# Query, key and value projections as three rounded products, with one buffer of transposed tokens

### What is the reference?

```python
xn = _layer_norm(x, norm1_w, norm1_b)
# ... padded and cut into windows of 14 x 14 tokens
qkv = win.reshape(Bn, N, D) @ qkv_w + qkv_b          # D = 384, output 3 * 384
attn = jnp.einsum('bqc,bkc->bqk', q * scale, k) + rel_h + rel_w
out = jnp.einsum('bqk,bkc->bqc', jax.nn.softmax(attn), v) @ proj_w + proj_b
x = shortcut + out
x = x + (gelu(layer_norm(x) @ fc1_w + fc1_b) @ fc2_w + fc2_b)
# then _L1_conv_ref: Hartley transform, two small layers of blocks, the inverse
```

### What was edited?

The weights are split once at the start into a rounded high part (ScalarE) and the remainder (VectorE), and so is each transposed token tile. Each projection adds three products per 128 channels: high by high, high by low, low by high. A tile's full f32 values pass through one small buffer `xT` of 128 tokens, whose next use waits for the subtraction. The high and low tokens have one buffer each and no parity. The values are kept for two groups instead of a whole image, the value staging `vst` shares memory with `qst`, and the raw weights lie in `attnT` at the start. The order of tasks and the `place(...)` lists are changed with it.

```diff
--- before.py
+++ after.py
@@ -89,7 +89,7 @@
 PIECES = [(0, 2 * KEYS), (2 * KEYS, 2 * KEYS), (NF, TOK - NF)]
 VGROUPS = [(0, 4), (4, 8), (8, 12), (12, 13)]
 FIRST_BANK = [2, 3, 4, 5, 6, 7, 0, 1, 2, 3, 4, 5, 6, 7, 0]
-TASKS = ["q0", "q1", "q2", "k0", "h0", "h1", "k1", "t0", "w0", "w1", "t1", "x0", "x1", "x2", "x3"]
+TASKS = ["q0", "q1", "q2", "k0", "h0", "h1", "k1", "t0", "t1", "w0", "w1", "x0", "x1", "x2", "x3"]
 NTASK = len(TASKS)
 
 
@@ -156,16 +156,16 @@
         BESIDE[u].append((kind, ahead, g, n))
 
 
-place("aggregate", 1, 0, [5])
-place("transpose", 1, 0, [9, 10, 12, 12, 14, 15, 16, 20, 22, 23])
-place("project", 0, 1, [0, 1, 2, 2, 3, 3, 3, 4, 5, 5, 6, 7, 7, 7, 8])
-place("project", 0, 2, [8, 9, 10, 11, 13, 14, 15, 16, 16, 16, 18, 19, 20, 21, 21])
-place("project", 1, 0, [24, 24, 25, 25, 28, 29, 29, 29, 29, 29, 30, 31, 31, 32, 32])
-place("out", -1, 0, [13, 17, 17, 19, 22, 26, 27, 29])
-place("spread", 1, 0, [0, 0, 0, 0, 3, 3, 3, 4, 4, 4])
-place("normalise", 1, 0, [8, 8, 8, 9, 9, 9, 10, 11, 12, 12])
-INVERSE_AT = 6
-RESIDUAL = {23: (0, 0), 24: (0, 1), 25: (0, 2), 26: (0, 3), 0: (-1, 4), 1: (-1, 5), 2: (-1, 6), 3: (-1, 7)}
+place("aggregate", 1, 0, [6])
+place("transpose", 1, 0, [17, 19, 19, 22, 22, 22, 22, 22, 22, 23])
+place("project", 0, 1, [0, 0, 1, 2, 2, 3, 4, 5, 6, 6, 6, 7, 8, 8, 9])
+place("project", 0, 2, [9, 10, 11, 12, 13, 14, 14, 15, 16, 17, 18, 20, 21, 21, 21])
+place("project", 1, 0, [24, 24, 25, 26, 26, 28, 28, 28, 29, 29, 29, 31, 31, 32, 32])
+place("out", -1, 0, [10, 11, 18, 20, 23, 27, 29, 30])
+place("spread", 1, 0, [0, 1, 1, 1, 1, 3, 4, 5, 5, 5])
+place("normalise", 1, 0, [9, 9, 9, 9, 9, 9, 10, 11, 12, 12])
+INVERSE_AT = 7
+RESIDUAL = {24: (0, 0), 25: (0, 1), 26: (0, 2), 27: (0, 3), 1: (-1, 4), 2: (-1, 5), 3: (-1, 6), 4: (-1, 7)}
 LEAD = NU
 BANKED = ("out", "project", "transpose")
 ORDER = [(u, n) for u in range(NU) for n, w in enumerate(BESIDE[u]) if w[0] in BANKED]
@@ -210,7 +210,10 @@
         def sem(name):
             return ctx.enter_context(nc.semaphore("a_" + name))
 
-        wqkv = sb("wqkv", [P, CC, 3 * D])
+        def rounded(name, shape):
+            return ctx.enter_context(nc.sbuf_tensor(name, shape, F32R))
+
+        w_hi, w_lo = rounded("w_hi", [P, CC, 3 * D]), rounded("w_lo", [P, CC, 3 * D])
         wproj = sb("wproj", [P, CC, D])
         qkb = sb("qkb", [P, 2 * NG])
         vb = sb("vb", [P, CC])
@@ -218,16 +221,18 @@
         lnp = sb("lnp", [P, 2, CC])
         relw = sb("relw", [P, 2, WS, HD])
         ident = sb("ident", [P, P])
-        xT = sb("xT", [P, 2, CC, TOK])
+        xT_hi, xT_lo = rounded("xT_hi", [P, CC, TOK]), rounded("xT_lo", [P, CC, TOK])
+        xT = sb("xT", [P, CC, P])
         kaug = sb("kaug", [P, NG, 2, NWIN, KEYS])
         qaug = sb("qaug", [P, 2, 2, TOK])
         attnT = sb("attnT", [P, 2, CC, TOK])
-        v = sb("v", [KCH, NV, D])
+        v = sb("v", [KCH, 2, NV, P])
         xin = sb("xin", [P, NTL, D])
         xr = sb("xr", [P, NT, D])
         qstd = sb("qstd", [P, TOK])
         hrow = sb("hrow", [P, TOK])
-        qst, kst, wst, vst = (sb(n, [P, TOK]) for n in ("qst", "kst", "wst", "vst"))
+        qst, kst, wst = (sb(n, [P, TOK]) for n in ("qst", "kst", "wst"))
+        vst = qst
         kb = sb("kb", [P, NG])
         prob = sb("prob", [P, 3, GH, KEYS])
         probT = sb("probT", [KCH, 2, 2, 4 * KCH])
@@ -244,7 +249,8 @@
         weights_loaded, small_loaded, zeroed = sem("wload"), sem("small"), sem("zero")
         xin_loaded, xr_loaded = sem("xin"), [sem(f"xr{h}") for h in range(2)]
         stats1, aggr1, var1_eps, rstd1_ready, xh_ready = sem("bn1"), sem("ag1"), sem("var1"), sem("rstd1"), sem("xh")
-        xhT_done, xnT_ready = sem("lnT"), sem("xnt")
+        xhT_done, xnT_ready, xT_hi_ready, xT_lo_ready = sem("lnT"), sem("xnt"), sem("xnh"), sem("xnl")
+        w_hi_ready, w_lo_ready = sem("wh"), sem("wl")
         proj_done, q_plain, q_ready, v_ready, kb_ready = sem("proj"), sem("qstd"), sem("qev"), sem("vev"), sem("kb")
         k0_ready, k1_ready = sem("kev0"), sem("kev1")
         rows_ready, columns_ready = sem("relr"), sem("relc")
@@ -256,6 +262,8 @@
         res1_ready, out_done, x1_ready = sem("xrb"), sem("mm1"), sem("x1")
         x1_stored, tables_loaded, late_loaded, constants = sem("store"), sem("tables"), sem("late"), sem("const")
         pad_keys, dve_gate, pe_gate = sem("pad_keys"), sem("dve_gate"), sem("pe_gate")
+
+        wqkv = attnT.rearrange("p a c t -> p (a c t)")[:, 0:CC * 3 * D].rearrange("p (c n) -> p c n", c=CC)
 
         N_SMALL = 16 * 5
         N_TABLES = 16 * (2 * GH + 2)
@@ -443,7 +451,7 @@
             act.dma_start(lnp[:, 1, :], w["norm1_b"]).then_inc(small_loaded, 16)
             act.dma_start(qkb[:, :], w["qk_b"]).then_inc(small_loaded, 16)
             act.dma_start(vb[:, :], w["v_b"]).then_inc(small_loaded, 16)
-            act.dma_start(wqkv[:, :, :], w["qkv_w"].rearrange("(k p) n -> p k n", p=P)).then_inc(weights_loaded, 16)
+            act.dma_start(wqkv, w["qkv_w"].rearrange("(k p) n -> p k n", p=P)).then_inc(weights_loaded, 16)
 
             def exps(j, q):
                 at, nq = j * PAIR + q, queries(q % NU)
@@ -461,11 +469,16 @@
             def normalised(i, parity, t, bank):
 
                 act.wait_ge(xhT_done, i * NTL + t + 1)
+                done = i * NTL + t
+                if done:
+                    act.wait_ge(xT_lo_ready, done)
                 at, n = CHUNKS[TILES[t][0]][1], sum(tokens(m) for m in TILES[t])
                 for c in range(CC):
-                    last = nc.scalar.activation(xT[:, parity, c, at:at + n], ps[:, bank, c * n:(c + 1) * n], ACT.Identity,
+                    last = nc.scalar.activation(xT[:, c, 0:n], ps[:, bank, c * n:(c + 1) * n], ACT.Identity,
                                                 bias=lnp[:, 1, c:c + 1], scale=lnp[:, 0, c:c + 1])
                 last.then_inc(xnT_ready, 1)
+                act.wait_ge(xnT_ready, done + 1)
+                nc.scalar.activation(xT_hi[:, :, at:at + n], xT[:, :, 0:n], ACT.Identity).then_inc(xT_hi_ready, 1)
 
             def evacuate(i, g, n, bank):
                 kind, h = TASKS[n][0], int(TASKS[n][1])
@@ -483,6 +496,8 @@
                     last.then_inc(rows_ready, 1)
                     return
                 if kind == "t":
+                    if h == 0:
+                        act.wait_ge(q_placed, (group + 1) * N_PLACED)
                     nc.scalar.activation(vst[:, h * HALF:(h + 1) * HALF], ps[:, bank, :], ACT.Identity).then_inc(vt_ready, 1)
                     return
                 if kind == "k":
@@ -502,6 +517,9 @@
                 nc.scalar.activation(qst[:, first:first + size], src, ACT.Identity, bias=qkb[:, g:g + 1]).then_inc(q_ready, 1)
 
             act.wait_ge(small_loaded, N_SMALL)
+            act.wait_ge(weights_loaded, 16)
+            for c in range(CC):
+                nc.scalar.activation(w_hi[:, c, :], wqkv[:, c, :], ACT.Identity).then_inc(w_hi_ready, 1)
             for t in range(NTL):
                 normalised(0, 0, t, t % 8)
 
@@ -594,7 +612,7 @@
                     lo, hi = VGROUPS[h]
                     nk = tokens(lo)
                     src = ps[0:nk, bank, 0:(hi - lo) * P].rearrange("p (n c) -> p n c", c=P)
-                    nc.vector.tensor_copy(v[0:nk, lo:hi, g * P:(g + 1) * P], src).then_inc(v_ready, 1)
+                    nc.vector.tensor_copy(v[0:nk, (i * NG + g) % 2, lo:hi, :], src).then_inc(v_ready, 1)
 
             def spread(i, t):
                 n = sum(tokens(m) for m in TILES[t])
@@ -614,6 +632,12 @@
                 dve.wait_ge(aggr1, (i + 1) * NTL)
                 nc.vector.tensor_scalar(xin[0:n, t, :], xin[0:n, t, :], mv1[0:n, t, 0:1], rstd1[0:n, t:t + 1],
                                         ALU.subtract, ALU.mult).then_inc(xh_ready, 1)
+
+            def low_part(i, t):
+                at, n = CHUNKS[TILES[t][0]][1], sum(tokens(m) for m in TILES[t])
+                dve.wait_ge(xT_hi_ready, i * NTL + t + 1)
+                nc.vector.tensor_tensor(xT_lo[:, :, at:at + n], xT[:, :, 0:n], xT_hi[:, :, at:at + n].bitcast(F32),
+                                        ALU.subtract).then_inc(xT_lo_ready, 1)
 
             def projected(i, t, bank):
                 dve.wait_ge(res1_ready, i * NT + t + 1)
@@ -627,6 +651,12 @@
             aggregate(0)
             for t in range(NTL):
                 normalise(0, t)
+            for c in range(CC):
+                dve.wait_ge(w_hi_ready, c + 1)
+                nc.vector.tensor_tensor(w_lo[:, c, :], wqkv[:, c, :], w_hi[:, c, :].bitcast(F32), ALU.subtract)\
+                    .then_inc(w_lo_ready, 1)
+            for t in range(NTL):
+                low_part(0, t)
             dve.wait_ge(zeroed, N_ZERO)
             pad(0)
             for n in range(NTASK):
@@ -658,6 +688,8 @@
                         aggregate(image)
                     elif kind == "normalise":
                         normalise(image, k)
+                    elif kind == "transpose":
```

(18 more changed lines are left out.)

### What does the profiler show before the change?

One profiled execution on the slowest core, in us unless ns is written; L12 is line 12 of the kernel. 1 busy time (PEld: TensorE's weight loads), 2 busy tenths in 40 slices (PEclk: granted clock), 3 DMA queues, 4 the chain that ended last, 5 costly groups with the idle time before them and its releaser, 6 DMA issues. The chain is left out here.

```text
span 2791.4 us, 59031 instructions
## 1 busy us (share of the span) xinstructions
PE 2605.6 (93%) x22868; PEld 1915.1 (69%) x22868; DVE 1270.8 (46%) x2751; ACT 1231.9 (44%) x3738; POOL 690.2 (25%) x668
## 2 busy tenths in 40 slices
PE   4999999999999999999599999999999969999996
PEld 2665666666666666666388888988888856667663
DVE  3656556565655656556333333333333333333335
ACT  2564545554554555454344344434434414444440
POOL 0333333433433343334211111111111111110110
PEclk9999999999999999999799999999999979999998
DMA  5211221212222221121411111111111035653338
GB/s 148 60 42 41 68 60 49 77 46 59 63 71 57 58 65 38 49 61 40 140 35 37 45 54 34 42 53 40 37 45 54 23 93 164 156 145 87 89 84 296
DMA packets 132686, 202.82 MB, mean 73 GB/s; under 512 B 39124, under 2 KB 116820, under 8 KB 131140
## 3 DMA queue, kind: packets, MB, share of 16 engines
q1 hardware_dynamic: 111016, 170.40, 22.3%
q10 hardware_dynamic: 21472, 29.67, 3.0%
HBM read 98.55 MB, written 63.70 MB: 58 GB/s over the span
## 5 line engine op out<-in xcount | busy, mean ns | idle before, releaser
L455 ACT ACTIVATE prob<-ps,nmax 98x196 f32<-98x196 f32 (+2 forms) x1056 | 433.4, 425 | 486.0 <-DVE nmax L535 485.9
L426 POOL TENSOR_TENSOR prob<-prob,rinv 98x784 f32<-98x784 f32 (+2 forms) x264 | 393.8, 1492 | 808.4 <-DVE rinv L541 808.2
L710 PE MATMUL ps<-xT,wqkv 128*128 128x512 f32 (+2 forms) x1008 | 406.6, 545 | 8.4 <-ACT xT L466 7.0
L535 DVE TENSOR_REDUCE nmax<-ps 98x4 f32<-98x784 f32 (+2 forms) x264 | 255.8, 969 | 182.9 <-PE ps L776 175.0
L710 PEld LDWEIGHTS ps<-xT,wqkv 128*128 128x128 f32 x1008 | 181.9, 191 | 148.4 <-issue 105.2
L1074 ACT ACTIVATE p_hid<-psp,p_fc1b 128x512 f32<-128x512 f32 x192 | 132.3, 689 | 338.0 <-PE psp L1169 218.6
L776 PE MATMUL ps<-kaug,qaug 64*98 64x196 f32 (+2 forms) x2496 | 239.0, 343 | 35.1 <-DVE attnT L572 17.8
L1167 PE MATMUL psp<-p_w_hi,p_hid_hi 128*128 128x384 f32 x768 | 266.4, 347 | 0.0
L1168 PE MATMUL psp<-p_w_lo,p_hid_hi 128*128 128x384 f32 x768 | 258.8, 337 | 0.0
L1169 PE MATMUL psp<-p_w_hi,p_hid_lo 128*128 128x384 f32 x768 | 258.7, 337 | 0.0
L776 PEld LDWEIGHTS ps<-kaug,qaug 64*98 64x98 f32 (+2 forms) x2496 | 146.1, 146 | 162.9 <-issue 135.6
(11 more groups left out here) (144 smaller groups left out, 4264.1 us busy)
## 6 DMA issues: line engine op xcount, KB each, us to landing
ztm<-z SPq DMA_DIRECT2D x68, 192.0 KB, 3.6
y<-yo ACTq DMA_DIRECT2D x17, 768.0 KB, 3.4
xr<-in_x SPq DMA_DIRECT2D x16, 768.0 KB, 4.7
qaug<-qst SPq DMA_DIRECT2D x96, 128.0 KB, 2.4
qaug<-wst SPq DMA_DIRECT2D x96, 128.0 KB, 2.4
x<-xr SPq DMA_DIRECT2D x16, 768.0 KB, 3.9
p_xt<-x SPq DMA_DIRECT2D x64, 192.0 KB, 3.0
x<-p_xt SPq DMA_DIRECT2D x64, 192.0 KB, 2.3
```

What stands on the lines that cost most here:

```text
L426: nc.gpsimd.tensor_tensor(pr, pr, rinv[0:nq, q % 3, :].unsqueeze(2).to_broadcast([nq, GH, KEYS]), ALU.mult).then_inc(prob_ready, 1)
L455: last = nc.scalar.activation(prob[0:nq, q % 3, head, :], ps[0:nq, 2 * (q % 2) + head % 2, (head // 2) * KEYS:(head // 2 + 1) * KEYS], ACT ...
L535: nc.vector.tensor_reduce(nmax[0:nq, q % 3, :].rearrange("p (a b) -> p a b", b=2), src, AX.X, ALU.max, negate=True).then_inc(max_ready, 1)
L710: last = nc.tensor.matmul(ps[:, bank, 0:size], wqkv[:, c, base:base + P], xT[:, parity, c, first:first + size], start=(c == 0), stop=(c == ...
```

### What were the times without the change?

| | |
|---|---|
| Median of 3 runs | 2794.28 us (2794.07 to 2799.48) |
| Profiled execution | 2793.29 us, span 2791.4 us |
| TensorE busy in the span | 93%, weight loads 69% |
| VectorE, ScalarE, GpSimd busy | 46%, 44%, 25% |
| 90 to 400 us: TensorE busy | 296.62 of 310 us, granted clock 0.99 |
| 700 to 1000 us: TensorE, VectorE, ScalarE busy | 292.12, 180.08, 162.61 of 300 us |
| Projection matmuls (L710), busy | 406.6 us |

### Faster or slower?

Slower: a run takes 1.4% more time than it did.

The changed kernel takes 2831.64 us (median of 4 runs, 2829.0 to 2841.61) against 2794.20 us before, a ratio of 1.0137 (95% interval 1.0117 to 1.0157): slower by 37 us, above the top of the range. The profiled execution took 2831.55 us with a span of 2829.8 us, 38.4 us more than before.

What follows compares the result with a forecast made beforehand. The prediction took TensorE, nearly always busy in the attention stage, as the bound: 2794 - 99 (rounded products) + 15 (start) + 50 (waiting at the burst) = 2760 us, range 2722 to 2792.

Steps and rivals of the forecast that it cites:

- Rounded products take 99 us off TensorE: Attention-stage projections: rounded products in place of plain f32 shorten 512-, 392- and 240-column tasks, 99 us less on TensorE.
- The start costs 15 us: Before the first projection: token tiles pass one small buffer at about 2.3 us each, after weight splitting; +15 us.
- Waiting in and behind the burst costs 50 us: Unit 22, six of ten next-image transposes: TensorE waits for tiles there and after, seven times 7 us, 50 us.
- The strongest way to a slower kernel: Unit 22's burst also delays exponentials and maxima, 14 us or more per image; about 2813 us; chance of slower 0.06.

Runs made afterwards that it cites:

- The products alone: Kernel before, its order and two token buffers kept, with rounded products put in and the tokens' low part left out: 2741.42 us, ratio 0.9809.

### Why was the prediction wrong?

It said 2760 us, 34 us faster; the change is 37 us slower. The main cause is the burst of late transposes. With one buffer of tokens the new order transposes the next image's tiles late, six of ten in one unit, and each tile now holds one of two PSUM banks for 2.15 us. TensorE waits there and then runs at half clock. With the same products, but two buffers and the old order, and the tokens' low part left out, the kernel took 2741.4 us. The 92 us between the spans of the two (90 between the medians) are 44 us of idle time, 33 us of the same matmuls taking longer, nearly all by a lower clock, and 16 us of a later start.

With the places of the changed kernel kept, the time followed the time of a tile: 2831.6 us at 2.15 us a tile, 2803.8 at 1.45 (two small buffers) and 2776.1 at 0.97 (no small buffer, no low part). With a tile cleared by one activation, gain and bias left out too, it took 2750.5 us. So of the 90 us, 55 went with the longer time of a tile, the start included, and 35 stayed with the late places at about the tile time of the kernel before. How much of these 35 us the single buffer forces is not shown.

- *Rounded products take 99 us off TensorE.* This term was sized too large (its parts add up to 99.8). The products alone brought 54 us, with 59.2 us less busy time. The sum set a plain task of 512 columns with both of its ends, 2.78 us, against nine rounded products without ends, 2.10 us. A task pays about 0.1 us at each end, plain or rounded: two plain ones back to back take 5.35 us and not 5.56, and a single rounded one takes 2.30 us. So the saving is 0.48 us and not 0.68; with 0.37 us for 392 columns and 0.20 for 240, by the records' starts at full clock, 96 x 0.48 + 48 x 0.37 + 24 x 0.20 comes to about 69 us. Of the 10 us between this and the 59.2, about 6 are clock; the rest stays open. The spacing inside the nine matmuls was right (0.70 us for three). The Trainium skill, in "FP8 and Floating Point Precision", section "TensorE Precision Notes", says that true f32 takes four passes through the array. The trace comes near it: inside a task a plain product of 512 columns takes 2.57 / 3 = 0.86 us, 3.7 times the 0.233 us of a rounded one.
- *The start costs 15 us.* Right: 13.4 us, with 2.16 us a tile against the 2.3 assumed. With no small buffer the first projection came at 38.95 us in place of 55.67.
- *Waiting in and behind the burst costs 50 us.* Right in size: idle time grew by 51.3 us. Two small buffers took back 24 us of it, no small buffer 39, and a tile in one step 50.
- *The missing term is the clock.* This step failed: the sum priced gaps as idle time only. Behind each burst the granted clock is at its lower level, 1.2 GHz, and the same eight matmuls take 1.63 us instead of 0.91. With one buffer, the new order and plain f32, the same matmuls as before were busy for 1279.4 us in place of 1244.0, while idle time grew by only 12 us; the kernel took 2841.6 us. The clock was the larger part of that loss: some 31 of the 35 us of busy time, as TensorE was busy for 65.7 us at the lower level from 90 us on, against 4.5 before. The Trainium skill, in "TensorE: Matmul & The Clock Gate", section "A second HAM failure mode: psum-queue depth-cycling", describes a kernel in which TensorE's short idle times while cycling through PSUM banks make the clock swing between its two levels. This trace agrees: 0.75 and 0.74 in the two stretches of 10 us that hold and follow the waits.
- *The strongest way to a slower kernel* named the same burst, but as ScalarE and VectorE held up for 14 us or more an image and 2813 us in all, with a chance of 0.06. The place was right. The path and the size were not: idle time was as in the main forecast, and half clock came on top.

TensorE's busy time fell by 26.5 us, where the sum had 99. Of these 72.5 us, 39.8 are missing with the products alone too, and 32.7 came with the one buffer and its order. They are the 72 us between forecast and result.

### What carries over to other kernels?

When TensorE is nearly always busy (96% in the attention stage here), a new wait costs its idle time and then, as here, a stretch at half clock; price both, even where each single gap is only 2 us. Where two PSUM banks pass work in turn, look at the time for which one piece of work holds its bank. Here a shorter tile gave back up to 81 us, start included, and taking the six tiles of a row apart made the kernel slower (2885.3 against 2831.6 us). Compare busy times of kernels with the same matmuls: here most of each difference was the clock, 31 of 32.7 us and some 31 of 35.4 us. Before two task times are set against each other, see that both hold their ends or neither does.

### What did the runs show of the hardware?

- Idle gaps of 2.17, 0.50, 0.49 and 0.50 us within 6 us, with three transposes after each, were followed by matmuls at 1.2 GHz. Longer gaps (2.17, 1.68, 1.40, 1.40 us) in the same place did not make the loss larger: 1217.5 us busy for the same 16099 matmuls in both kernels. No run parts the gaps from the short transposes between them.
- A projection task pays about 0.1 us at each end, plain (5.35 us for two back to back, 2.78 us for one) or rounded (2.30 us for one, 0.70 us for three products inside), where its neighbours are matmuls on a part of the array. Tasks back to back pay it only at their outer ends.
- Moving ten short transposes per image between places changed the kernel's time by up to 90 us (2794.4 against 2884.6 us), though in the kernel before they fill TensorE for about 5 us an image (32.3 us for the 210 from 90 us on).
